# Gather stage of a graph layer: picks of eight columns by one packed comparison and one packed multiplication

### What does this kernel compute?

```python
def gnn(x, edge_row, edge_col, edge_val, weight, b):
    h = jnp.matmul(x, weight)
    msgs = edge_val[:, None] * h[edge_col]
    return jax.ops.segment_sum(msgs, edge_row, num_segments=N_NODES) + b

x = x + gnn(_layernorm(x), src, dst, edge_weight, L0_gnn_weight, L0_gnn_b)
x = x + ffn(_layernorm(x), ...)      # top 2 of 8 experts, gelu, 256 -> 512 -> 256
```

### What does the change do?

VectorE makes the picks of eight columns (OCT) at once. `take_parts` copies, for the 16 columns of a step, the destination number of each edge and the two parts of its weight, each value twice side by side (`near2`, `weight2`), so that every operand of what follows has pairs of adjacent f16 values. `make_picks` then compares: one tensor_tensor over 8x128 elements per partition writes `same`; a second over 8x2x128 elements multiplies `same` by the two parts of the weight and writes `picks`, which has two buffers of eight columns. Both read two operands from SBUF. The old operation read `ramp16` alone, with one value of `near` and one of the weight per partition as scalars. The picks of the first eight columns of a step are now made in the step before, behind its eighth addition; those of the last eight at the start of the step, ahead of its first addition. TensorE waits for picks once in eight columns.

```diff
--- before.py
+++ after.py
@@ -230,7 +230,13 @@
         own_group = work[:, 0:GROUPS * GROUPS // 2].bitcast(F16)
         place = work[:, OCT * P:OCT * P + OCT * SLOTS // 2].bitcast(F16).rearrange("p (c n) -> p c n", c=OCT)
         moved = work[:, OCT * P + OCT * SLOTS // 2:].bitcast(F16).rearrange("p (s c f n) -> p s c f n", s=2, c=OCT, f=4)
-        pick = work[:, 0:4 * P].bitcast(F16).rearrange("p (s w n) -> p s w n", s=4, w=2)
+        same = work[:, 0:OCT * P // 2].bitcast(F16).rearrange("p (c n) -> p c n", c=OCT)
+        picks_at = OCT * P // 2
+        picks = work[:, picks_at:picks_at + 2 * OCT * P].bitcast(F16).rearrange("p (s c w n) -> p s c w n", s=2, c=OCT, w=2)
+        twice_at = picks_at + 2 * OCT * P
+        near2 = work[:, twice_at:twice_at + 2 * PER].bitcast(F16).rearrange("p (s c d) -> p s c d", s=2, d=2)
+        weight2 = work[:, twice_at + 2 * PER:twice_at + 6 * PER].bitcast(F16).rearrange("p (s c f d) -> p s c f d", s=2, c=PER, f=2)
+        weights = recs_f[:, SLOTT + SLOTT // 2:SLOTT + 3 * SLOTT // 2].bitcast(F16).rearrange("p (f t) -> p f t", f=2)
         rows = sb("rows", [P, PER, D])
 
 
@@ -363,7 +369,7 @@
         s_word, s_wgt, s_recs_done = sem("s_word"), sem("s_wgt"), sem("s_recs_done")
         s_now, s_biased = sem("s_now"), sem("s_biased")
         s_row = [sem(f"s_row{k}") for k in range(PER)]
-        s_pick, s_sum, s_acc = sem("s_pick"), sem("s_sum"), sem("s_acc")
+        s_twice, s_same, s_pick, s_sum, s_acc = (sem(n) for n in ("s_twice", "s_same", "s_pick", "s_sum", "s_acc"))
         s_rt_dve, s_rt_act, s_rtT_pe, s_rtT_act, s_lg_pe, s_x1st = (sem(n) for n in (
             "s_rt_dve", "s_rt_act", "s_rtT_pe", "s_rtT_act", "s_lg_pe", "s_x1st"))
         s_y, s_low = sem("s_y"), sem("s_low")
@@ -788,12 +794,13 @@
                 for sub in range(2):
                     for k in range(PER):
                         n = PER * (2 * i + sub) + k
-                        pe.wait_ge(s_pick, 2 * n + 2)
+                        if k % OCT == 0:
+                            pe.wait_ge(s_pick, 2 * (2 * i + sub) + k // OCT + 1)
                         pe.wait_ge(s_row[k], 16 * (2 * i + sub + 1))
                         if not (is_first(i) and sub == 0 and k < 4):
                             pe.wait_ge(s_acc, n - 3)
                         for m, (w, at_) in enumerate(((0, 0), (0, D), (1, 0))):
-                            last = mm(bank[k % 4][:, 0:D], pick[:, k % 4, w, :], row16[:, k, at_:at_ + D],
+                            last = mm(bank[k % 4][:, 0:D], picks[:, k // OCT, k % OCT, w, :], row16[:, k, at_:at_ + D],
                                       start=m == 0, stop=m == 2)
                         last.then_inc(s_sum, 1)
 
@@ -1418,13 +1425,34 @@
                     dve.wait_ge(s_sum, PER * (step_ - 1))
                 v.tensor_copy(now_i[:, sub, :], gidx[:, bass.ds(PER * step_, PER)]).then_inc(s_now, 1)
 
-            def make_pick(i, sub, k):
-                n = PER * (2 * i + sub) + k
-                if not (is_first(i) and sub == 0 and k < 4):
-                    dve.wait_ge(s_sum, n - 3)
-                for w, t in enumerate((whigh, wlow)):
-                    v.tensor_scalar(pick[:, k % 4, w, :], ramp16[:, :], near[:, bass.ds(n, 1)], t[:, bass.ds(n, 1)],
-                                    ALU.is_equal, ALU.mult).then_inc(s_pick, 1)
+            def take_parts(i, sub):
+                step_ = 2 * i + sub
+                v.tensor_copy(near2[:, sub], near[:, bass.ds(PER * step_, PER)].unsqueeze(2)
+                              .broadcast_to([P, PER, 2])).then_inc(s_twice, 1)
+                v.tensor_copy(weight2[:, sub], weights[:, :, bass.ds(PER * step_, PER)].rearrange("p f t -> p t f")
+                              .unsqueeze(3).broadcast_to([P, PER, 2, 2])).then_inc(s_twice, 1)
+
+            def make_picks(i, sub, h):
+                step_ = 2 * i + sub
+                o = 2 * step_ + h
+                began = is_first(i) and sub == 0
+                cols = slice(OCT * h, OCT * h + OCT)
+                if h == 0:
+                    dve.wait_ge(s_twice, 2 * step_ + 2)
+                if not (began and h == 0):
+                    dve.wait_ge(s_pick, o)
+                v.tensor_tensor(same[:, :, :].rearrange("p c (n w) -> p c n w", w=2),
+                                ramp16[:, :].rearrange("p (n w) -> p n w", w=2).unsqueeze(1)
+                                .broadcast_to([P, OCT, P // 2, 2]),
+                                near2[:, sub, cols, :].unsqueeze(2).broadcast_to([P, OCT, P // 2, 2]),
+                                ALU.is_equal).then_inc(s_same, 1)
+                dve.wait_ge(s_same, o + 1)
+                if not began:
+                    dve.wait_ge(s_sum, OCT * (o - 1))
+                shape = [P, OCT, 2, P // 2, 2]
+                v.tensor_tensor(picks[:, h].rearrange("p c f (n w) -> p c f n w", w=2),
+                                same[:, :, :].rearrange("p c (n w) -> p c n w", w=2).unsqueeze(2).broadcast_to(shape),
+                                weight2[:, sub, cols, :, :].unsqueeze(3).broadcast_to(shape), ALU.mult).then_inc(s_pick, 1)
 
             def add_sum(i, sub, k, where):
                 n = PER * (2 * i + sub) + k
@@ -1436,20 +1464,23 @@
 
             def sum_step(i):
                 for sub in range(2):
-                    make_pick(i, sub, 0)
-                    make_pick(i, sub, 1)
-                    if sub == 0:
-                        take_index(i, 1)
-                    elif not is_last(i, STEPS // 2):
-                        take_index(i + 1, 0)
+                    later = (i, 1) if sub == 0 else (i + 1, 0)
+                    more = not (sub and is_last(i, STEPS // 2))
+                    if more:
+                        take_index(*later)
+                        take_parts(*later)
                     where = loads(dve, tile_bin[0:1, bass.ds(PER * (2 * i + sub), PER)], NT - 1)
                     for k in range(PER):
-                        if k + 2 < PER:
-                            make_pick(i, sub, k + 2)
+                        if k == 0:
+                            make_picks(i, sub, 1)
+                        if k == OCT and more:
+                            make_picks(*later, 0)
                         add_sum(i, sub, k, where[k])
 
             dve.wait_ge(s_tbl, 8)
             take_index(0, 0)
+            take_parts(0, 0)
+            make_picks(0, 0, 0)
             rounds(dve, STEPS // 2, sum_step)
 
             dve.wait_ge(s_acc, SLOTT)
```

### What does the profiler show before the change?

The page is one execution under the profiler, slowest core; times in us unless marked ns, Lnnn a source line. Parts: engine busy times, 40 slices in busy tenths (PEclk is TensorE's granted clock), DMA queues, the critical chain, the costliest instruction groups (busy, mean ns, idle before and its releaser), DMA issues. The chain is left out here.

```text
span 4372.5 us, 74300 instructions
## 1 busy us (share of the span) xinstructions
PE 2888.7 (66%) x15532; PEld 1565.5 (36%) x15533; DVE 3152.6 (72%) x9239; ACT 986.4 (23%) x4362; POOL 2515.4 (58%) x2230
## 2 busy tenths in 40 slices
PE   5687788884566656666666666666654438888884
PEld 1244444442222222222222222222214437777773
DVE  7788889888677767777777777776768756666553
ACT  0256656662000000000000000000006634333331
POOL 0022333333777777777777777777765774444442
PEclk9788889996555555555555555555555559999997
DMA  1033251112333333333333333333325334444446
GB/s 65 13 90 112 46 151 35 36 36 43 98 97 98 98 97 98 97 97 97 97 98 99 97 98 96 98 97 98 97 65 197 123 113 74 78 78 78 77 81 154
DMA packets 238201, 393.29 MB, mean 90 GB/s; under 512 B 62051, under 2 KB 174787, under 8 KB 235674
## 3 DMA queue, kind: packets, MB, share of 16 engines
q0 software_dynamic: 139968, 261.07, 24.4%
q1 hardware_dynamic: 90586, 114.49, 8.6%
q10 hardware_dynamic: 7552, 16.78, 1.1%
HBM read 309.04 MB, written 109.19 MB: 96 GB/s over the span
## 5 line engine op out<-in xcount | busy, mean ns | idle before, releaser
L598 POOL DMA_INDIRECT rows<-h_rows,now_i x1664 | 1661.8, 999 | 540.4 <-issue 387.8
L796 PE MATMUL bank<-rows,work 128*128 128x256 f16 x4992 | 1314.0, 405 | 859.4 <-DVE work L1426 441.0
L1426 DVE TENSOR_SCALAR work<-ramp,recs 128x128 f16<-128x128 f16 x3328 | 1000.5, 353 | 126.1 <-PE bank L796 112.1
L796 PEld LDWEIGHTS bank<-rows,work 128*128 128x128 f16 x4992 | 486.5, 121 | 1686.9 <-DVE work L1426 1138.7
L1435 DVE TENSOR_TENSOR acc<-acc,bank 128x256 f32 x1664 | 697.8, 419 | 497.1 <-PE bank L796 490.7
L634 POOL DMA_INDIRECT sums<-rows,node_st x212 | 335.1, 1580 | 397.2 <-DMA sums<-rows,node_st 328.8
L1004 ACT ACTIVATE std<-mv,eps 128x14 f32<-128x14 f32 x7 | 2.1, 307 | 2181.7 <-DVE mv L1465 2181.6
L574 POOL DMA_INDIRECT sorted_even<-stage,target_i x70 | 141.7, 2024 | 544.8 <-DVE target_i L1275 506.8
L905 ACT ACTIVATE recs<-bank 128x98 f16<-128x98 f32 x1568 | 369.7, 267 | 261.5 <-PE bank L694 215.4
L841 PE MATMUL bank<-acc,recs 128*128 x2544 | 305.9, 283 | 82.3 <-DVE recs L1665 81.9
L905 ACT ACTIVATION_READ_ACCUMULATOR recs<-bank 128x1 f32 x1568 | 343.2, 223 | 20.0 <-issue 20.0
(11 more groups left out here) (250 smaller groups left out, 3128.8 us busy)
## 6 DMA issues: line engine op xcount, KB each, us to landing
recs<-expert_in SPq DMA_DIRECT2D x106, 260.0 KB, 3.2
rows<-h_rows,now_i POOLq DMA_INDIRECT x1664, 2.8
h_rows<-recs SPq DMA_DIRECT2D x14, 896.0 KB, 4.3
sums<-acc SPq DMA_DIRECT2D x7, 1792.0 KB, 15.8
out_dram<-sums SPq DMA_DIRECT2D x4, 3125.0 KB, 26.5
xin<-in_x_dram SPq DMA_DIRECT2D x97, 128.0 KB, 2.1
acc<-in_x_dram SPq DMA_DIRECT2D x6, 1792.0 KB
rows<-in_L_ffn_W_dram ACTq DMA_DIRECT2D x16, 512.0 KB, 8.4
```

The lines of the kernel that those rows point to most:

```text
L598: pool.indirect_dma_start(out=row16[:, k, :], out_offset=None, in_=h_rows[:, :], in_offset=bass.IndirectOffsetOnAxis(ap=now_i[:, sub, k:k ...
L796: last = mm(bank[k % 4][:, 0:D], pick[:, k % 4, w, :], row16[:, k, at_:at_ + D], start=m == 0, stop=m == 2)
L1426: v.tensor_scalar(pick[:, k % 4, w, :], ramp16[:, :], near[:, bass.ds(n, 1)], t[:, bass.ds(n, 1)], ALU.is_equal, ALU.mult).then_inc(s_pick, 1)
```

### How fast was the old version?

| | before |
|---|---|
| time, median of 3 (lowest to highest) | 4372.28 us (4367.26 to 4376.41) |
| the profiled execution's own time | 4374.3 us |
| its span in the trace | 4372.5 us |
| busy: TensorE matmul / VectorE / ScalarE / GpSimd | 66% / 72% / 23% / 58% |
| gathers (L598 POOL) | 1664, busy 1661.8 us, mean 999 ns |
| picks (L1426 DVE) | 3328, busy 1000.5 us, mean 353 ns |
| additions (L1435 DVE) | 1664, busy 697.8 us, mean 419 ns |
| granted TensorE clock, mean | 0.666 of full speed |

### Faster or slower?

New time over old: 1.0313, so slower.

| | before | after |
|---|---|---|
| time, median | 4373.77 us (4367.26 to 4376.41, 4 runs) | 4511.68 us (4507.26 to 4515.04, 4 runs) |
| ratio | | 1.0313, 95% interval 1.030 to 1.0325 |
| span in the trace | 4372.5 us | 4513.1 us |
| first to last gather issued | 1093.6 to 3261.4 us | 1090.0 to 3404.9 us |
| busy sum of the 1664 gathers | 1661.8 us | 1808.8 us |

A forecast was written before the change was run, and what follows sets the result against it. GpSimd's descriptor making was taken to bound the gather stage. VectorE's relief counted for about nothing, and gathers held by the new operations for about 90 us, against about 4368 us unchanged: 4460 us predicted, range 4385 to 4580.

The forecast's parts named there:

- The bound: Gather stage: GpSimd makes descriptors of one gather after another, 0.999 us each and 0.30 us to the next; picks off the path.
- The prices of the new operations: VectorE, per eight columns: the added comparison costs 0.69 us and the added multiplication about 1.22 us.
- The gain set against them: VectorE, gather stage: sixteen operations of 0.354 us removed, gaining some 3.8 us per eight columns, worth about nothing to the end.
- The cost carried over from another stage: Gather stage: operations reading two SBUF tiles stretch GpSimd's DMA, as in sorting, 2.49 us instead of 1.55 us.
- the term of the moment: Gather stage: by the rows' phase, the comparison delays a gather by only 0.25 to 0.4 us, 50 to 85 us in all.
- The uniform average: Gather stage: by uniform phase, with entry between the operations, a burst costs GpSimd 0.6 us, 125 us over 208 bursts.
- The upper figure of 245 us: Gather stage: without entry for a gather between comparison and multiplication, the cost would be up to 245 us.
- The way to the other side: Gather stage: gathers read indices in the gaps or wait for nothing; about 4368 us, no change; within 0.2% given 0.13.

### Why the time rose by 138 us, and where the prediction was right and wrong

**The main cause.** GpSimd issues one gather after another, and nothing else sets the pace of the gather stage. The change gave VectorE two bulk operations that read two tiles in SBUF, a comparison and then a multiplication, once for every eight columns. A gather instruction that begins while such an operation runs stands still until 0.13 us before that operation's end: one that began at 2017.92 us, inside a multiplication that ran from 2017.81 to 2019.04, took 1.99 us instead of 1.00 us. This lengthened the 1664 gathers from 1661.8 to 1808.8 us in sum, 147 us, and the stage by the same 147 us. Counted from the median gather (998 ns) the lengthening is 149 us, of which 138 us arose in the multiplications (1.23 us each, 208 of them) and 11 us in the comparisons (0.69 us). With the duplicated operands moved to PSUM, and everything else of the change kept, no gather was lengthened and the kernel took 4368.6 us, beside 4373.4 us for the kernel before; with the change as it was made it took 4511.7 us beside 4373.8 us. With the operands in SBUF but the multiplication at the slow pace of that version (2.30 us) it took 4724.5 us, so the slow pace is not what let the gathers through. The measured rise is 9 us less than the lengthening: in the traces the gathers began 3.6 us earlier and the part behind them became about 3 us shorter, and the rest is the spread between executions; what made these few microseconds wasn't followed.

**The bound, right.** The prediction took GpSimd's descriptor work, 0.999 us for a gather and 0.30 us to the next, as the bound of the stage, and so took the relief of VectorE as worth nothing. The version with PSUM operands shows this by itself: 1000.5 us of picks gone, the stage's pace unchanged at 768 gathers in 1000 us, and a ratio of 0.9993 with the interval 0.9983 to 1.0002.

**The prices of the new operations, right.** 0.69 us for the comparison was read from an operation of 1024 elements in the sorting stage, and 1.22 us for the multiplication was put between those of 1024 and 2560 elements. They took 0.689 and 1.228 us. The gain set against them was too large: the prediction put VectorE's relief at 3.8 us per eight columns, counting sixteen old picks of 0.354 us. These overlap, and 3328 of them kept VectorE busy for 1000.5 us, which is 4.8 us per eight columns, so the relief was 2.9 us. Nothing in the forecast hung on it, since it was taken as worth nothing to the end.

**The cost carried over from another stage, right in its kind, too narrow in its terms.** In the sorting stage an indirect DMA of GpSimd took 2.49 us instead of 1.55 us when it began inside a multiplication of VectorE, and the prediction held that the gathers would be stretched in the same way. They were, and the end of the operation is indeed what lets the gather go on. The sorting stage had the same distance: its DMA began at 573.87 and waited 0.94 us, so it went on at 574.81, 0.13 us before the multiplication's end at 574.94. A gather is also let in between two operations that follow each other at once: with the multiplication in four pieces the lengthening was 44 us and the kernel took 4415.3 us. The prediction named as the kind of operation one that reads two tiles in SBUF, and that was too narrow. A copy of 2048 f16 elements with one input, at 0.70 us, in place of the multiplication, still gave 4436.5 us, with gathers held to 0.13 us before its end.

The Trainium skill, page "SBUF — State Buffer", section "Who interferes with whom", says that a VectorE instruction with two inputs in SBUF contends with a GpSimd instruction that reads SBUF, that copies in a mode with two ports do so too, and that an instruction with at most one input in SBUF outside those modes does not. The runs agree with the first and the third: the multiplication from SBUF held gathers by 138 us in sum (348 us at 2.30 us each), the same multiplication with one operand in PSUM by 0. They fit the second: the copy held them by 57 us, and 0.70 us for 2048 elements is a faster pace than the multiplication's 1.23 us, but the trace does not show in which mode an operation ran.

**The size: the term of the moment was mis-sized, by a row that was not typical.** The prediction worked with 90 us. That lay between 50 to 85 us, by a moment read from the trace before, and 125 us, by uniform moments (0.6 us for each of 208 pairs of comparison and multiplication). The lengthening was 147 us. The moment was that of one addition, from 3231.99 to 3232.41 us, which left 0.31 us to the next gather, so that the comparison would meet that gather and delay it by 0.25 to 0.4 us. But that addition is the seventh of the 103rd of 104 steps, and the last 50 or so of the 1664 columns ran in another rhythm than the rest. The new pair stands behind the eighth addition, and in the first 101 steps of the kernel before, that addition ended 0.85 to 1.05 us before the next gather in 97 of 101 cases. In the middle of the stage, before the change:

```profile
2024.51 0.42 DVE L1435 TENSOR_TENSOR acc<-acc,bank 128x256 f32 x1 [0.45 <-PE bank L796]
2024.60 1.00 POOL L598 DMA_INDIRECT rows<-h_rows,now_i  x1 [0.30 <-PE bank L796]
...
2025.90 0.99 POOL L598 DMA_INDIRECT rows<-h_rows,now_i  x1 [0.30 <-issue]
```

By the prediction's own prices a comparison begun at 2024.93 would have ended at 2025.62 and the multiplication at 2026.84, so the gather of 2025.90 would have begun inside the multiplication and waited 0.94 us. This is what came: with the change made, a comparison began at 2016.99 and had ended before the gather of 2017.92, and the multiplication, which began at 2017.81, held that gather for 0.99 us. Of the 104 multiplications behind an eighth addition 97 cost 0.8 us or more, 94 us in all. The 104 at the start of a step, where the moment varies, cost 43 us. The change hardly moved the moment behind the eighth addition: the addition began 0.08 us before a gather in the median of the trace before, and 0.02 us before one in the trace after. With the comparison and the multiplication issued one column apart, so that only the moments changed, the time was 4453.7 us.

The uniform average, 125 us, came nearer, but partly by luck: it gives 0.6 us to every pair, while the multiplications behind the eighth addition cost 0.90 us each and those at the start of a step 0.42 us. The upper figure of 245 us, for no entry between the two operations, comes out of the same prices as (1.91 - 0.65) x 208 = 262 us; the version in four pieces shows that there is such entry. The measured 4511.7 us lies within the range of 4385 to 4580 us, 52 us above the 4460 us that the mis-sized term gave.

**The way to the other side.** The prediction gave 13% to gathers that are not held, as beside the old picks, with about 4368 us. This is what the kernel does with the operands in PSUM (4368.6 us); from SBUF it did not happen.

### What carries over to other kernels?

Where GpSimd's indirect DMAs set the pace, weigh what VectorE runs beside them by its operands and by the length of one operation, not by its busy time: fewer and larger operations that read two tiles in SBUF can cost a gather up to their length each time, and a VectorE busy for 60% of the span gave a slower kernel than one busy for 72%. One operand in PSUM takes the cost away where VectorE has the time for it (2.29 us instead of 1.23 us here); shorter pieces reduce it (147 to 44 us of lengthening). A bulk copy with one input in SBUF can hold gathers too (57 us in sum here). Before a moment is read from one row of a trace, see whether it is the moment of most steps, and of the very instruction behind which the new work will stand: here the row came from the last steps of the stage, where 0.31 us was left instead of 0.96 us.

### What did the runs show of the hardware?

- A gather is held only if it begins inside the operation. Multiplications and comparisons that began 0.2 us or more after a gather began did not lengthen it in any version; with the two issued a column apart, 49 gathers had one begin in their first 0.2 us, and none of these was lengthened either. Operations that ran when the gather began held it up to 0.13 us before their own end, the same 0.13 us for the multiplication at 1.23 us, at 2.30 us, and for the copy at 0.70 us. The comparison that the copy follows at once is an exception: it held gathers up to 0.06 us before its end, and why was not followed.
- In eleven cases of the kernel after, a gather began 0.00 to 0.04 us after a multiplication. The multiplication did not hold it, and took 1.26 to 1.30 us instead of 1.23.
- The old picks (128 elements, one input in SBUF) did hold gathers, for a few hundredths of a microsecond. Before the change 48 gathers took over 1015 ns: the first of the stage (1086 ns), two with no pick running (1055 ns), and 45 that had begun 0.11 to 0.17 us after the start of a pick. These 45 were lengthened by 0.02 to 0.07 us, 1.7 us in all. With the PSUM operands, where the picks were gone, no gather but the first of the stage (1086 ns again) took over 1016 ns.
- Additions in f32 with one operand in SBUF and one in PSUM held none: with the PSUM operands 805 gathers began while one ran, and the longest of these took 0.01 us more than the median.
- The multiplication of 2048 elements took 1228 ns with both operands in f16 in SBUF, 2297 ns with the weights in f32 in SBUF, and 2288 ns with them in f32 in PSUM.
